# A feature-crossing tower: the layer-3 contraction in two row halves, and a transposed copy with its two inner dimensions exchanged

## The chip, the cores and the metric

The kernel runs on one core of one Trainium2 chip. The metric is the device time of one execution in microseconds. Before the change the median of 3 runs is 769.75 us (769.1 to 770.2).

## What the reference computes

For 512 samples, 40 fields each look up a row of 16 numbers in a table of their own: e is (512, 40, 16). Three crossing layers follow, each of width 128, and then a small tower:

```python
x = x0                                            # (b, 40, 16), fields m, place d
for k in (k0, k1, k2):                            # k: (128, width of x, 40)
    x = jnp.einsum('bhd,bmd,ohm->bod', x, x0, k)  # (b, 128, 16)
    outputs.append(jnp.sum(x, axis=-1))           # (b, 128)
z = jnp.concatenate(outputs, axis=1)              # (b, 384)
h = jnp.concatenate([z, dense_ctx], axis=1)       # (b, 400)
h = jnp.maximum(h @ W_top1 + b_top1, 0.0)         # 512 wide
h = jnp.maximum(h @ W_top2 + b_top2, 0.0)         # 256 wide
y = h @ W_top3
```

Of the third layer only the sum over the place d is wanted. So it can be had by first contracting x2 with x0 over the place, G[b, h, m] = sum over d of x2[b, h, d] x0[b, m, d], and then z3[o, b] = sum over h, m of k2[o, h, m] G[b, h, m]. That first step is the contraction that the change touches.

## The kernel before

**Tiling.** The samples come in 4 tiles of 128. A tile has 128 x 16 = 2048 pairs (sample, place); they are worked in 4 chunks (`CHUNKS`, index q) of 512 pairs, and a chunk in 4 groups (`NG`, index n) of 128 pairs, which are 8 samples (`GB`) of 16 places. Each group has 10 blocks of 4 fields. So a tile has 160 slots (`TSLOTS`, index k; s is the slot within a chunk, 0 to 39).

**Layer 2, the bulk (L720).** In each slot TensorE (PE) multiplies the 128 pairs of the group by the weights of 4 fields (512 columns) in three matmuls of a high and low split, into one of the PSUM banks 0 to 3. What comes out is multiplied by x0 of the pair and field and added up over the fields: in every second slot ("Y") by VectorE (DVE, L609, L613), in the others ("Z") by ScalarE (ACT, L452) into `tmp_z`, which GpSimd (POOL, L355) adds. At the fourth slot of the next group VectorE adds the partial sums into `x2t` (L582).

**The contraction (`contract`, L689 to L697).** In the slots 7, 17, 27 and 37 of each chunk (`AT_G`) TensorE contracts the group before over the place. `x2t` holds 128 rows, one for each (sample, place), and is the stationary operand. The moving operand `diag` has the same 128 rows and, for each of 8 samples, 41 columns: the 40 fields and a column of ones (from `mask`). It is filled only where the row belongs to the sample; elsewhere it is zero. That is one fp32 matmul of 128 rows and 8 x 41 = 328 columns into bank 7 (`MISC`), and ScalarE copies it out into `gsb` (`contracted`, L425 to L427). It runs 65 times. The eight DMAs of `spread` (L309 to L314) write the blocks of `diag` from `x0t`.

**Layer 3 (`layer3`, L699 to L703).** For the 128 samples of a tile, 40 small matmuls add up z3 in bank 5 (`L3_BANK`), 5 in each of the slots 29 to 36 of the last chunk; ScalarE copies z3 out afterwards (L462). For the last tile they stand in the tail of the program (L797).

**Turning the input (`turn` L653, `took_turned` L406).** The gathered rows of the next tile are split in three bf16 parts. In the slots 31 and 34 of chunk q = 2 (`AT_TURN`) TensorE transposes them, 8 places a time (`DT`), into bank 7: the bank then holds (place, sample). ScalarE copies them into `x0s`, in which the place is innermost (sample, place). The copy's access pattern walks place outside, sample inside: it reads PSUM in one run, and writes 2-byte numbers 32 bytes apart. Bank 7 has one user at a time: a later user waits in `bank_free` (L649) for ScalarE's count `s_took` of copies out. At the start of the program the same copies stand in two pieces, 256 elements and 768 elements a partition.

**The order** is written out by hand: every engine runs the same list of slots, what stands in which slot is set by the constants at L64 to L73, and the engines are tied by semaphores alone. The first three tiles are a hardware loop, the last tile and the tail stand behind it. The tail starts the tower's first layer: `top1(i, 0)` has 128 rows, `top1(i, 3)` has the 16 rows of the dense inputs.

## Time and profile before

| | |
|---|---|
| median of 3 runs | 769.75 us |
| the profiled execution | 771.99 us |
| its span (first to last instruction) | 770.2 us |
| mean granted TensorE clock | 0.984 of full speed |
| busy: PE, PE weight loads, DVE, ACT, POOL | 89%, 63%, 73%, 62%, 65% |

The profile's rows name engine, line, operation and operands. PE is the stream of matmuls, PEld the weight loads that run beside it. The end of a matmul is modelled and reaches into the next one, so the time that a matmul takes on a busy PE is read from one start to the next, or from the chain of waits, and not from its own duration. An fp32 matmul leaves two records, a float32r or bf16 matmul one. Busy shares are means over the span; in the first ~77 us the core loads weights and gathers, and layer 2 has not begun.

### The profile page before, as it was taken

Reading aid. Unit: us, or ns where it says so; the run is one execution under the profiler, and the core shown is the slowest. Engines: PE = TensorE matmul, PEld = TensorE weight load, DVE = VectorE, ACT = ScalarE, POOL = GpSimd, SP = SyncE. Lnnn points to the kernel's source line nnn. Section 1 sums busy time; section 2 is a strip of 40 time slices with the busy share of each in tenths; the row PEclk is TensorE's granted clock in tenths of the full one; section 3 lists DMA queues with packets and bytes.
Section 4 is the critical chain, followed back from the end, with each engine's and each line's share of the span. In section 5 each row is a group of like instructions: output and inputs, shape, how many; then the busy total and the mean of one; then the engine's idle time right before and its main releaser. Section 6 shows DMA issues by size and latency. Waiting matters only on the chain.

```text
span 770.2 us, 16395 instructions
## 1 busy us (share of the span) xinstructions
PE 687.8 (89%) x2827; PEld 486.1 (63%) x2827; DVE 563.4 (73%) x1510; ACT 480.1 (62%) x1437; POOL 498.4 (65%) x430
## 2 busy tenths in 40 slices
PE   0047999998899899998898999997999999999998
PEld 0033676765678677765677676764677777777763
DVE  3103789898684889988684988987876898989900
ACT  2005567678863676778754676778756676768712
POOL 6775588893674788883673888983774565655600
PEclk9997999999999999999999999999999999999999
DMA  8400202120120303030110303030210211110000
GB/s 311 120 6 10 82 20 81 21 89 11 43 58 6 92 12 94 8 95 5 57 43 6 96 7 95 12 91 3 75 26 27 70 38 58 47 49 2 0 2 0
DMA packets 34541, 37.93 MB, mean 49 GB/s; under 512 B 17549, under 2 KB 20781, under 8 KB 34166
## 3 DMA queue, kind: packets, MB, share of 16 engines
q1 hardware_dynamic: 28982, 35.31, 14.3%
q0 software_dynamic: 5440, 1.40, 2.0%
q14 instruction: 89, 0.73, 0.3%
q8 instruction: 30, 0.49, 0.3%
HBM read 9.56 MB, written 0.00 MB: 12 GB/s over the span
## 4 chain that ended last, share of the span: by engine, by line
PE 75%; issue 8%; POOL 5%; DVE 4%; ACT 4%; DMA 1%; DVEq 1%; SPq 0%; POOLq 0%; ACTq 0%
PE ps L720 50%; PE ps L686 12%; POOL emb L344 5%; PE ps L701 5%; PE ps L695 4%; DVE acc L613 3%; ACT x0s L408 2%; PE ps L788 2%; ACT tmp_z L452 1%; PE ps L812 1%; DMA v<-u 1%; DVEq L245 1%; PE ps L657 0%; DVE parts L551 0%; DVE p L555 0%
## 5 line engine op out<-in xcount | busy, mean ns | idle before, releaser
L355 POOL TENSOR_TENSOR acc<-acc,tmp_z 128x512 f32<-128x512 f32 x256 | 331.7, 1296 | 189.8 <-ACT tmp_z L452 174.2
L452 ACT ACTIVATE tmp_z<-ps,x0t 128x128 f32<-128x128 f32 x1024 | 294.7, 374 | 135.6 <-PE ps L720 113.5
L613 DVE SCALAR_TENSOR_TENSOR acc<-ps,x0t,acc 128x128 f32<-128x128 f32 x1152 | 326.1, 343 | 60.6 <-PE ps L720 46.2
L720 PE MATMUL ps<-k1h,x1h 128*128 128x512 f32 x640 | 307.7, 481 | 8.4 <-DVE acc L613 4.8
L720 PE MATMUL ps<-k1l,x1h 128*128 128x512 f32 x640 | 254.0, 397 | 0.0
L720 PE MATMUL ps<-k1h,x1l 128*128 128x512 f32 x640 | 253.3, 396 | 0.0
L344 POOL DMA_INDIRECT emb<-in_tbl,ids_now x170 | 166.5, 980 | 45.3 <-issue 21.0
L720 PEld LDWEIGHTS ps<-k1h,x1h 128*128 128x128 f32 x640 | 121.0, 189 | 73.6 <-DVE acc L613 35.8
L720 PEld LDWEIGHTS ps<-k1l,x1h 128*128 128x128 f32 x640 | 121.5, 190 | 41.1 <-issue 18.6
L720 PEld LDWEIGHTS ps<-k1h,x1l 128*128 128x128 f32 x640 | 121.2, 189 | 29.7
L686 PE MATMUL ps<-p,k0w 120*128 120x512 f32 x224 | 117.5, 606 | 2.2 <-DVE p L555 2.0
L582 DVE TENSOR_REDUCE x2t<-acc 128x128 f32<-128x768 f32 x65 | 100.0, 1539 | 15.7 <-DVE acc L613 12.5
L452 ACT ACTIVATE acc<-ps,x0t 128x128 f32<-128x128 f32 x256 | 73.4, 369 | 47.0 <-PE ps L720 46.6
L555 DVE TENSOR_TENSOR p<-ps,v 120x512 f32<-120x512 f32 x105 | 72.2, 688 | 6.4 <-DMA v<-u 3.0
L695 PE MATMUL ps<-diag,x2t 128*128 128x328 f32 x130 | 49.9, 466 | 9.2 <-ACT x0s L408 7.3
L609 DVE TENSOR_SCALAR acc<-ps,x0t 128x128 f32<-128x128 f32 x128 | 38.9, 345 | 21.6 <-PE ps L720 19.6
L426 ACT COPY gsb<-ps 128x328 f32<-128x328 f32 x65 | 49.2, 756 | 8.2 <-PE ps L695 6.3
L686 PEld LDWEIGHTS ps<-p,k0w 120*128 120x128 f32 x224 | 42.2, 193 | 17.4 <-DVE p L555 7.0
L756 PE MATMUL ps<-k1h 128*128 128x512 f32 x30 | 9.2, 478 | 48.9 <-ACT parts L399 48.9
L701 PEld LDWEIGHTS ps<-gsb,k2w 128*128 128x128 f32 x320 | 40.3, 191 | 5.3 <-issue 3.0
L701 PE MATMUL ps<-gsb,k2w 128*128 128x128 f32 (+1 forms) x320 | 40.7, 278 | 0.0
L695 PEld LDWEIGHTS ps<-diag,x2t 128*128 128x128 f32 x130 | 23.6, 192 | 25.7 <-issue 12.1
(50 smaller groups left out, 206.5 us busy)
## 6 DMA issues: line engine op xcount, KB each, us to landing
v<-u SPq DMA_DIRECT2D x315, 80.0 KB
emb<-in_tbl,ids_now POOLq DMA_INDIRECT x170, 2.7
k1raw<-in_k SPq DMA_DIRECT2D x1, 2560.0 KB, 12.5
k2w<-in_k SPq DMA_DIRECT2D x1, 2560.0 KB, 18.8
diag<-x0t SPq DMA_DIRECT2D x128, 10.0 KB
w<-in_W_top SPq DMA_DIRECT2D x1, 768.0 KB, 20.2
consts<-in_consts SPq DMA_DIRECT2D x1, 564.0 KB, 4.1
w<-in_W_top SPq DMA_DIRECT2D x1, 512.0 KB, 19.9
```

Source lines behind the costliest of these rows:

```text
L344: nc.gpsimd.indirect_dma_start(emb[:, m * D:(m + 1) * D], None, t_[f"tbl_{m}"], bass.IndirectOffsetOnAxis(ap=ids_now[:, m:m + 1], axis=0)) ...
L355: nc.gpsimd.tensor_tensor(acc[:, n % 2, ACC:, :], acc[:, n % 2, ACC:, :], tmp_z[:, (adds(k) - 1) % TMP_RING, :, :], ALU.add).then_inc(s_ad ...
L426: nc.scalar.copy(gsb[:, :, place * GB:(place + 1) * GB].rearrange("p m b -> p b m"), ps[:, MISC, 0:GB * (M + 1)].rearrange("p (b m) -> p b ...
L452: last_ = nc.scalar.activation(out[:, r, :], ps[:, k % BLK_BANKS, r * H:(r + 1) * H], ACT.Copy, scale=x0t[:, q % 2, n, m:m + 1])
L555: nc.vector.tensor_tensor(p1[:, at % P1_RING, :], straight, shifted, ALU.mult).then_inc(s_p1, 1)
L582: nc.vector.tensor_reduce(x2t[:, slot, :], acc[:, slot, :, :].rearrange("p r h -> p h r"), AX.X, ALU.add).then_inc(s_x2t, 1)
L609: nc.vector.tensor_scalar(out, src, factor, None, ALU.mult).then_inc(s_y4, 1)
L613: nc.vector.scalar_tensor_tensor(out=out, in0=src, scalar=factor, in1=out, op0=ALU.mult, op1=ALU.add).then_inc(s_y4, 1)
L686: nc.tensor.matmul(ps[:, ACC1, :], k0w[:, i, :], p1[:, (K1B * q + i) % P1_RING, :], start=(i == 0), stop=(i == K1B - 1)).then_inc(s_mm1, 1)
L695: nc.tensor.matmul(ps[:, MISC, 0:GB * (M + 1)], x2t[:, (g - 1) % 2, :], diag[:, q % 2, n, :, :].rearrange("p b m -> p (b m)"), start=True, ...
L701: mm = nc.tensor.matmul(ps[:, bank, 0:n], k2w[:, m, :], gsb[:, m, 0:n], start=(m == 0), stop=(m == M - 1))
L720: mm = nc.tensor.matmul(ps[:, k % BLK_BANKS, :], x_[:, q % 2, cols], w_[:, R * b:R * (b + 1), :].rearrange("p m o -> p (m o)"), start=(i = ...
```

## The change

The contraction is made of two matmuls: one has the rows 0 to 63 (the first 4 samples of the group), the other the rows 64 to 127. Each has 4 x 41 = 164 columns, the first into bank 6 and the second into bank 7; `diag` and `mask` are half as wide. ScalarE still copies the 328 numbers out in one instruction, which now spans the two banks. A new semaphore `s_half` counts the first half. Since bank 6 is used in every contraction and was layer 2's `U1_BANK`, the banks of `U1` and layer 3 are exchanged, layer 3 runs 6 fields a slot and ends in slot 35, and the contraction of slot 37 waits for its copy out (`s_z3`). In the tail the waits `s_y4` and `s_z4` come earlier. And the copy into `x0s` walks sample outside, place inside.

```diff
--- before.py
+++ after.py
@@ -28,6 +28,8 @@
 CH = 512
 CHUNKS = D * P // CH
 GB = P // D
+HALVES = 2
+HB = GB // HALVES
 NG = CH // P
 TG = NG * CHUNKS
 DT = 8
@@ -70,8 +72,8 @@
 AT_TURN = (31, 34)
 AT_SPLIT = 22
 AT_L3 = 29
-L3_STEP = 5
-AT_L3_END = AT_L3 + M // L3_STEP
+L3_STEP = 6
+AT_L3_END = AT_L3 + -(-M // L3_STEP)
 
 FIRST = 32
 WARM = 30
@@ -156,8 +158,8 @@
         acc = sb("acc", [P, 2, ACC + R, H])
         tmp_z = sb("tmp_z", [P, TMP_RING, R, H])
         x2t = sb("x2t", [P, 2, H])
-        diag = sb("diag", [P, 2, NG, GB, M + 1])
-        mask = sb("mask", [P, GB])
+        diag = sb("diag", [P, 2, NG, HB, M + 1])
+        mask = sb("mask", [P, HB])
         gsb = sb("gsb", [H, M + 1, P + LAG])
         k1h = sb("k1h", [H, M, H], F32R)
         k1l = sb("k1l", [H, M, H], F32R)
@@ -189,9 +191,9 @@
 
 
         ps = ctx.enter_context(nc.psum_tensor("ps", [P, 8, CH], F32))
-        ACC1, L3_BANK, U1_BANK, MISC = 4, 5, 6, 7
+        ACC1, U1_BANK, L3_BANK, MISC = 4, 5, 6, 7
         V_BANKS = (5, 6)
-        H1_BANKS, H2_BANKS, Y_BANK = (4, 5, 6, 0), (1, 2), 3
+        H1_BANKS, H2_BANKS, Y_BANK = (4, 5, 0, 6), (1, 2), 3
 
         def sem(name):
             return ctx.enter_context(nc.semaphore(name))
@@ -223,6 +225,7 @@
         s_rest = sem("s_rest")
         s_part1 = sem("s_part1")
         s_parts = sem("s_parts")
+        s_half = sem("s_half")
         s_misc = sem("s_misc")
         s_took = sem("s_took")
         s_p1 = sem("s_p1")
@@ -311,7 +314,7 @@
                 wait_alone(sp, s_took, picked)
                 for b in range(GB):
                     rows = slice(b * D, (b + 1) * D)
-                    sp.dma_start(diag[rows, slot, :, b, 0:M], x0t[rows, slot, :, :]).then_inc(s_diag[slot], 16)
+                    sp.dma_start(diag[rows, slot, :, b % HB, 0:M], x0t[rows, slot, :, :]).then_inc(s_diag[slot], 16)
 
             def load_ids(rows, t):
 
@@ -391,7 +394,7 @@
                 nc.scalar.copy(k1h[:, m, :], k1raw[:, m, :]).then_inc(s_k1h, 1)
 
             emb_dm = emb[:, :].rearrange("p (m d) -> p d m", m=M)
-            x0_db = x0s[:, :].rearrange("p (b d) -> p d b", d=D)
+            x0_bd = x0s[:, :].rearrange("p (b d) -> p b d", d=D)
 
             def split0(t, part=2):
                 act.wait_ge(s_gather, gathered(t)) if part else act.wait_ge(s_first, FIRST * 16)
@@ -405,8 +408,8 @@
 
             def took_turned(i, bank, b, s):
 
-                nc.scalar.copy(x0_db[:, i * DT:(i + 1) * DT, b],
-                               ps[0:XK, bank, :].bitcast(BF16)[:, 0:DT * P].rearrange("p (d b) -> p d b", d=DT)[:, :, b]
+                nc.scalar.copy(x0_bd[:, b, i * DT:(i + 1) * DT],
+                               ps[0:XK, bank, :].bitcast(BF16)[:, 0:DT * P].rearrange("p (d b) -> p b d", d=DT)[:, b, :]
                                ).then_inc(s, 1)
 
             def took_u1(c, bank, value):
@@ -423,8 +426,9 @@
                                ps[:, MISC, 0:NG * M].rearrange("p (n m) -> p n m", m=M)).then_inc(s_took, 1)
 
             def contracted(place):
-                nc.scalar.copy(gsb[:, :, place * GB:(place + 1) * GB].rearrange("p m b -> p b m"),
-                               ps[:, MISC, 0:GB * (M + 1)].rearrange("p (b m) -> p b m", b=GB)).then_inc(s_took, 1)
+                nc.scalar.copy(gsb[:, :, place * GB:(place + 1) * GB].rearrange("p m (a b) -> p a b m", a=HALVES),
+                               ps[:, L3_BANK:MISC + 1, 0:HB * (M + 1)].rearrange("p a (b m) -> p a b m", b=HB)
+                               ).then_inc(s_took, 1)
 
             def lead_x1(c, slot):
 
@@ -478,6 +482,7 @@
 
 
                             wait_alone(act, s_z2, t + (BASE + (g == TG - 1 and not last)))
+                            wait_alone(act, s_half, t * TG + (BASE + g + 1))
                             wait_alone(act, s_misc, value)
                             place = g + 1 if last else (g + 1) % TG
                             contracted(place)
@@ -499,6 +504,7 @@
 
 
             end = misc_count(TILES - 1, CHUNKS - 1, "G", NG - 1, True)
+            act.wait_ge(s_half, BASE + TILES * TG + 1)
             act.wait_ge(s_misc, end + 1)
             contracted(TG + 1)
             act.wait_ge(s_took, end + 1)
@@ -526,7 +532,7 @@
                 nc.vector.memset(buf, 0.0).then_inc(s_zero, 1)
             dve.wait_ge(s_mask, 16)
             for i in range(2):
-                nc.vector.tensor_copy(diag[:, i, :, :, M], mask[:, :].unsqueeze(1).to_broadcast([P, NG, GB])
+                nc.vector.tensor_copy(diag[:, i, :, :, M], mask[:, :].unsqueeze(1).to_broadcast([P, NG, HB])
                                       ).then_inc(s_zero, 1)
             dve.wait_ge(s_zero, 5)
             dve.wait_ge(s_k0, 32)
@@ -643,7 +649,7 @@
 
         @block.tensor
         def _(pe):
-            for s in (s_misc, s_mm1, s_blk, s_l3):
+            for s in (s_misc, s_half, s_mm1, s_blk, s_l3):
                 pe.sem_inc(s, BASE)
 
             def bank_free(value):
@@ -692,9 +698,11 @@
                 pe.wait_ge(s_x2t, x2t_value)
                 pe.wait_ge(s_diag[q % 2], spread_count(t, q))
                 bank_free(value)
-                nc.tensor.matmul(ps[:, MISC, 0:GB * (M + 1)], x2t[:, (g - 1) % 2, :],
-                                 diag[:, q % 2, n, :, :].rearrange("p b m -> p (b m)"),
-                                 start=True, stop=True).then_inc(s_misc, 1)
+                for half in range(HALVES):
+                    rows = slice(half * HB * D, (half + 1) * HB * D)
+                    nc.tensor.matmul(ps[:, L3_BANK + half, 0:HB * (M + 1)], x2t[rows, (g - 1) % 2, :],
+                                     diag[rows, q % 2, n, :, :].rearrange("p b m -> p (b m)"),
+                                     start=True, stop=True).then_inc((s_half, s_misc)[half], 1)
 
             def layer3(bank, n, fields):
                 for m in fields:
@@ -731,7 +739,7 @@
 
                             pe.wait_ge(s_z3, t + BASE)
                             pe.wait_ge(s_took, misc_count(t, q, "G", (AT_L3 - 1) // BLOCKS, last))
-                        mm = layer3(L3_BANK, P, range((s - AT_L3) * L3_STEP, (s - AT_L3 + 1) * L3_STEP))
+                        mm = layer3(L3_BANK, P, range((s - AT_L3) * L3_STEP, min(M, (s - AT_L3 + 1) * L3_STEP)))
                         if s == AT_L3_END - 1:
                             mm.then_inc(s_l3, 1)
                     for at, what, i in misc_items(q, last):
@@ -747,6 +755,9 @@
                             bank_free(value)
                             turn(i, MISC, s_misc)
                         if what == "G":
+                            if q == CHUNKS - 1 and at >= AT_L3_END and not last:
+
+                                pe.wait_ge(s_z3, t + (BASE + 1))
                             contract(t, g, t * TG + (BASE + g + 1), value)
 
 
@@ -791,13 +802,13 @@
                 top1(i, 0, start=True)
                 top1(i, 3)
             contract(TILES - 1, TG, BASE + TILES * TG + 1, end + 1)
+            pe.wait_ge(s_y4, BASE + TILES * R * NY)
+            pe.wait_ge(s_z4, BASE + TILES * NZ)
             top1(2, 0, start=True)
             top1(2, 3)
             pe.wait_ge(s_took, end + 1)
             layer3(MISC, P + LAG, range(M)).then_inc(s_misc, 1)
 
-            pe.wait_ge(s_y4, BASE + TILES * R * NY)
-            pe.wait_ge(s_z4, BASE + TILES * NZ)
             top1(3, 0, start=True)
             top1(3, 3)
             pe.wait_ge(s_z2, BASE + TILES)
@@ -855,7 +866,7 @@
     consts[0:XK, COPIES:COPIES + M] = m_of[:, None] == fields[None, :]
     consts[:, COPIES + M:] = np.eye(P)
     a["consts"] = consts
-    a["mask"] = (np.arange(P)[:, None] // D == np.arange(GB)[None, :]).astype(np.float32)
+    a["mask"] = (np.arange(P)[:, None] // D % HB == np.arange(HB)[None, :]).astype(np.float32)
     return {k: np.ascontiguousarray(v) for k, v in a.items()}
```

What moves on TensorE at a contraction (here the one in slot 7 of a chunk inside the tile loop). `diag,x2t` is the contraction, `k1h,x1l` the last matmul of the slot's block, `k1h,x1h` the first of the next. Before:

```order
L720 MATMUL ps<-k1h,x1l 128x512
L692 REGISTER_ALU
L651 REGISTER_ALU [waits s_diag0,s_x2t]
L695 MATMUL ps<-diag,x2t 128x328 [waits s_took]
L715 REGISTER_ALU
L720 MATMUL ps<-k1h,x1h 128x512 [waits s_y4]
```

and now:

```order
L728 MATMUL ps<-k1h,x1l 128x512
L698 REGISTER_ALU
L657 REGISTER_ALU [waits s_diag0,s_x2t]
L703 MATMUL ps<-diag,x2t 128x164 [waits s_took]
L703 MATMUL ps<-diag,x2t 128x164
L723 REGISTER_ALU
L728 MATMUL ps<-k1h,x1h 128x512 [waits s_y4]
```

One matmul of 328 columns has become two of 164; their place in the row is the same, and nothing stands between the two.

The end of layer 3 in the last chunk of a tile, on TensorE, now (`gsb,k2w` is layer 3, `p,k0w` layer 1 of the next chunk):

```order
L709 MATMUL ps<-gsb,k2w 128x128 x4
L723 REGISTER_ALU
L728 MATMUL ps<-k1h,x1h 128x512 [waits s_y4]
L728 MATMUL ps<-k1l,x1h 128x512
L728 MATMUL ps<-k1h,x1l 128x512
L725 REGISTER_ALU
L728 MATMUL ps<-k1h,x1h 128x512 [waits s_z4]
L728 MATMUL ps<-k1l,x1h 128x512
L728 MATMUL ps<-k1h,x1l 128x512
L760 REGISTER_ALU
L698 REGISTER_ALU [waits s_z3]
L703 MATMUL ps<-diag,x2t 128x164 [waits s_took,s_diag1,s_x2t]
```

The last 4 of layer 3's matmuls stand two blocks ahead of the contraction of slot 37; before, 5 stood one block ahead of it and there was no wait for `s_z3` at it.

The two copies into `x0s` on ScalarE in the tile loop, before:

```order
L408 COPY x0s<-ps 120x8x128 [waits s_misc]
L245 REGISTER_ALU
L245 REGISTER_ALU [waits s_blk]
L452 ACTIVATE tmp_z<-ps,x0t 128x128 [waits s_add]
L452 ACTIVATE tmp_z<-ps,x0t 128x128 x3
L475 REGISTER_ALU
L408 COPY x0s<-ps 120x8x128 [waits s_misc]
```

and now:

```order
L411 COPY x0s<-ps 120x128x8 [waits s_misc]
L248 REGISTER_ALU
L248 REGISTER_ALU [waits s_blk]
L456 ACTIVATE tmp_z<-ps,x0t 128x128 [waits s_add]
L456 ACTIVATE tmp_z<-ps,x0t 128x128 x3
L479 REGISTER_ALU
L411 COPY x0s<-ps 120x128x8 [waits s_misc]
```

The place of the copies is the same; only the shape of the walk is another, 128 runs of 8 for 8 runs of 128.

## Rows read from the trace of the kernel before

**Rows 1.** The page: chain of work that ended last, shares by engine and line.
```profile
PE 75%; issue 8%; POOL 5%; DVE 4%; ACT 4%; DMA 1%; DVEq 1%; SPq 0%; POOLq 0%; ACTq 0%
```

**Rows 2.** Chain of waits, 300 to 320 us: start us, us, what.
```profile
300.53 2.79 PE ps L720 x12
...
304.19 0.55 PE ps L695 x2
```

**Rows 3.** What PE waited for: us in total, times, longest us.
```profile
PE ps L695 <- ACT x0s L408: 7.3, 3, 2.4
PE ps L657 <- ACT x0s L408: 4.9, 3, 1.6
...
PE ps L662 <- ACT x0s L408: 1.5, 1, 1.5
```

**Rows 4.** Timeline of PE, 180 to 206 us: start, us, line, operation, [idle before].
```profile
191.68 0.66 PE L657 MATMUL ps<-ident_b,parts 128*120 128x128 bf16 x8 [1.65 <-ACT x0s L408]
...
196.92 1.46 PE L695 MATMUL ps<-diag,x2t 128*128 128x328 f32 x2 [2.43 <-ACT x0s L408]
```

**Rows 5.** Timeline of ACT, same stretch.
```profile
187.04 4.58 ACT L408 COPY x0s<-ps 120x1024 bf16<-120x1024 bf16 x1 [0.17 <-PE ps L657]
...
192.37 4.50 ACT L408 COPY x0s<-ps 120x1024 bf16<-120x1024 bf16 x1
```

**Rows 6.** Chain of waits behind the second copy, first and third tile.
```profile
196.92 1.46 PE ps L695 x2
198.38 2.99 PE ps L720 x9
...
534.44 2.17 PE ps L720 x9
```

**Rows 7.** Stretches: us, busy of PE, PEld, DVE, ACT, POOL, granted clock, DMA.
```profile
198.40:200.20 1.80, 1.80 (x5) 1.41 (x5) 1.43 (x3) 1.46 (x5) 1.62 (x2) 0.50 0.02 5
200.20:202.00 1.80, 1.80 (x9) 1.39 (x9) 1.22 (x6) 1.05 (x5) 0.91 (x1) 0.99 0.00 0
```

**Rows 8.** ACT by line and shape: busy us, mean ns, idle before.
```profile
L426 ACT COPY gsb<-ps 128x328 f32<-128x328 f32 x65 | 49.2, 756 | 8.2 <-PE ps L695 6.3 <-ACT z L463 0.8
L408 ACT COPY x0s<-ps 120x1024 bf16<-120x1024 bf16 x6 | 27.2, 4534 | 0.5 <-PE ps L657 0.5
...
L399 ACT CAST parts<-emb 128x640 bf16<-128x640 f32 x3 | 4.0, 1319 | 0.0
...
L408 ACT COPY x0s<-ps 120x256 bf16<-120x256 bf16 x2 | 2.3, 1342 | 1.4 <-PE ps L657 1.4
L404 ACT CAST parts<-rest 128x640 bf16<-128x640 f32 x3 | 2.2, 724 | 8.3 <-DVE rest L546 8.3
```

**Rows 9.** Chain of waits at the start of the work, 58 to 66 us.
```profile
60.94 2.31 ACT x0s L408 x2
```

**Rows 10.** Timeline of PE in the tail, windows cut so that each record stands alone.
```profile
730.79 0.59 PE L788 MATMUL ps<-z,w 128*128 128x512 f32 x1
731.22 0.59 PE L788 MATMUL ps<-z,w 128*128 128x512 f32 x1
731.74 0.69 PE L788 MATMUL ps<-dense,w1d 16*128 16x512 f32 x1
732.27 0.59 PE L788 MATMUL ps<-dense,w1d 16*128 16x512 f32 x1
732.79 0.70 PE L788 MATMUL ps<-z,w 128*128 128x512 f32 x1
```

**Rows 11.** Chain of waits in layer 3 of the first tile.
```profile
231.38 1.11 PE ps L701 x10
```

**Rows 12.** Timeline of ACT and PE, end of the first tile.
```profile
242.59 0.60 ACT L433 CAST x1h<-ps 128x512 fp32r<-128x512 f32 x1
246.22 0.28 ACT L462 COPY z<-ps 128x128 f32 x1
...
244.78 0.71 PE L695 MATMUL ps<-diag,x2t 128*128 128x328 f32 x2
```

## The prediction, made before the changed kernel was run

> **What bounds the kernel now.** I began with the chain of the page: 75% of the span is TensorE, and no other engine has more than 5% [rows 1]. Next I read the chain of waits in a quiet stretch, to see whether TensorE has slack there. It has none: the chain is matmul behind matmul, 12 of layer 2 in 2.79 us, and each contraction stands in it with 0.55 us [rows 2]. So what a contraction gains or loses is gained or lost once for each of the 65. Then the list of what TensorE waited for: the largest wait once the tiles run is for ScalarE's copy into `x0s`, 7.3 us ahead of a contraction and 4.9 us ahead of the second transpose, three times each [rows 3]. The timeline puts them in slots 34 and 37 of the third chunk, idle 1.65 and 2.43 us [rows 4], while ScalarE is in two copies of 4.5 us each [rows 5]. The change works on both: it lengthens or shortens a link of the chain that recurs 65 times, and it shortens a copy behind which TensorE stands still.
>
> **The copy into x0s.** Before, 256 elements take 1342 ns and 1024 take 4534 ns [rows 8]: 4.16 ns an element, the price of 2-byte writes 32 bytes apart. Now the writes come in runs of 8 numbers, and it is the read of PSUM that jumps, by 256 bytes. No row shows such a read. Bounds: with nothing to pay it is a contiguous cast (640 elements, 724 ns [rows 8]), for 1024 elements 1.16 us. If the read costs what the write did it stays 4.5 us; if a part of the write's price stays too, 4.5 us plus the 0.95 us by which the strided read below exceeds the contiguous one over 1024 elements, 5.5 us. The nearest row is the cast of the same engine that reads with a jump and writes contiguously, 640 elements in 1319 ns [rows 8]: 1319 x 1024/640 = 2.11 us, which I take.
>
> What 2.11 us does: the first copy begins at 187.04 [rows 5] and ends at 189.15; TensorE comes for the second transpose at 191.68 - 1.65 = 190.03 [rows 4]: no wait. The transposes take some 0.5 us, the second copy ends at 192.6. TensorE needs 194.49 - 191.68 = 2.81 us from there to the contraction (194.49 is 196.92 less the idle 2.43), so it comes at 192.84: no wait either. Both go, 4.9 + 7.3 = 12.2 us [rows 3]. With them goes what the clock cost behind the longer one. In the first tile the contraction and the 9 matmuls after the gap take 1.46 + 2.99 = 4.45 us; the same work takes 0.55 + 9 x 2.79/12 = 2.64 us in the quiet stretch [rows 2, 6]. The granted clock is 0.50 there, the lower of the two levels (1.2 GHz), and 0.99 behind it [rows 7]. The second tile reads like the first; in the third, 9 matmuls take 2.17 us at once [rows 6], so nothing was lost. That is 2 x 1.8 = 3.6 us. What is late next is the chunk's edge: ScalarE's `x1h` and VectorE's `x1l` behind the second copy come about when TensorE wants them, for which I leave 0.4 us a tile. Sum: 12.2 + 3.6 - 1.2 = 14.6 us. At the start, two copies of 256 stand on the path with 2.31 us [rows 9]; at 2.06 ns an element plus a little each takes 0.6 us: 1.1 us less. The two copies of 768 are hidden by layer 1 and bring nothing. Together the copies bring 15.7 us. A copy of 1.16 us brings hardly more, since the waits are gone by then; one of 4.5 us brings nothing; one of 5.5 us costs about 2 us a tile, 6 us.
>
> The trace shows that the write with a jump is dear. The Trainium skill (SBUF — State Buffer, Specifications) adds a rule that speaks against the new walk: SBUF has lines of 16 bytes and needs two hits or more in a line for its full rate, and PSUM has lines of 8 bytes. By it the new write fills a whole line in each run and is cheap, but every read opens a new PSUM line. That the read is then as dear as the write was is the third rival below; no row here shows it.
>
> **The contraction.** It had two passes (an fp32 matmul leaves two records) of 328 columns, 0.55 us together [rows 2], so 0.275 us a pass. Now it has four passes of 164 columns, 0.1375 us each by the same rate. Laid end to end that is 0.55 us again. A gain needs the two halves to run beside each other, which they can since they have other rows of the array and other banks. Inside, the work then takes between 0.275 us (both halves fully beside each other) and 0.41 us (only the first half's second pass lies beside the second half's first, since matmuls go in order). The weight loads may widen that: layer 3's matmuls, of 128 columns, follow each other at 1.11/10 = 0.111 us [rows 11], and four such loads in a row are 0.44 us. I take the middle of the first two, 0.34 us.
>
> Against that stands the change of shape of the array, and the tail shows it. Two passes of 128 rows follow each other at 0.43 us (730.79, 731.22). Then comes the matmul of 16 rows: it starts 0.52 us after the pass ahead, and its own second pass 0.53 us after it, though each of these passes has 512 columns like the others; the next of 128 rows starts again 0.52 us later [rows 10]. So at each change of the row count 0.09 us are lost ahead of the first record and 0.10 us behind its start: 0.19 us, what a drained array and a weight load in the open would cost. In the contraction the row count changes twice, 128 to 64 and back to layer 2's 128: 0.38 us. Bounds: 0 (64 rows don't behave as 16 did) to 0.38 us. I take 0.38 us, since the rows show it at every change.
>
> Per contraction: 0.38 + 0.34 - 0.55 = +0.17 us; 65 times, 11.1 us more. The ends are 0.38 + 0.275 - 0.55 = +0.105 (6.8 us) and, with nothing overlapped, +0.38 (24.7 us); without a loss at the change of rows, 0 to -0.275 us.
>
> The rule of the Trainium skill here (TensorEngine Tiling (Array Packing), Key Properties) is that a change of the tiling mode drains the engine, while different tiles work in parallel within one mode. The trace bears out its first half for 16 rows by the 0.09 us; its second half no row shows. With the first half left out the sum would be 11.1 - 24.7 = 13.6 us lower; with the whole rule and full overlap it would be 11.1 - 6.8 = 4.3 us lower.
>
> **The rest.** ScalarE's copy out has 328 numbers as before, 756 ns [rows 8], and one more wait; ScalarE has 4% of the chain against TensorE's 75% [rows 1], so it costs nothing. Without that cover 65 waits of some 0.1 us would be 6.5 us; behind ScalarE's instruction stand the Z blocks, for which TensorE waits four slots later. The half-size `diag`: the same eight DMAs of the same size, on the same queue. Layer 3 in seven slots for eight: the same 40 matmuls. The new wait for `s_z3` in slot 37: layer 3 now ends in slot 35, and ScalarE, done with its cast at 243.2, is idle until 245 while the contraction comes at 244.78; the copy of 0.28 us fits into that [rows 12]. Without that cover it would be some 0.5 us in each of 3 tiles. In the tail the earlier waits are fulfilled when `x2t` is. All this: 0.
>
> **Sum.** Against the profiled execution of 771.99 us: -15.7 + 11.1 = -4.6, so 767.4 us. That execution lies 2.2 us above the median of 769.75; there the forecast is 765.1 us. Its own range, from full overlap to one pass beside another and with 1.5 us for the copies: 760 to 770.
>
> **Rivals.**
> 1. No loss at the change of rows. Against it: all four changes read in the tail show it; for it: none of them is to 64 rows, and a set of 64 rows is half the array. Then the contraction costs 0 to -0.14 us: 0 to -9 us, and with the copies 769.75 - 15.7 - (0 to 9) = 745 to 754, say 750.
> 2. Slower: the halves don't run beside each other. TensorE keeps matmuls in order, and the first pass of the second half may have to wait for its weights behind two other loads; then the interior is 0.48 to 0.55 us and each contraction +0.31 to +0.38. Over 65 that is +20.2 to +24.7, less 15.7: 774.2 to 778.8, say 777. The point from which it decides is a contraction of 0.55 + 15.7/65 = 0.79 us; above it the change loses.
> 3. The copy doesn't get faster, since the read of PSUM takes the place of the write. For it: neither engine of this trace reads PSUM with a jump, so nothing tells. Then 769.75 + 11.1 = 781.
> 4. The change doesn't do what it says: the halves run as full-height matmuls with the rest of the rows idle. Then there is neither a change of shape nor overlap, the contraction stays at 0.55 us, and only the copies count: 754.
>
> **Chances.** The forecast 0.38; rivals 1 and 4 together 0.22; rival 2 0.30; rival 3 0.10. A measurement of this kernel can tell 0.2%, 1.5 us, from no change. The forecast's own range is faster for three quarters and within 0.2% for the rest: faster 0.28 + 0.22 = 0.50; within 0.2%, 0.10 and some 0.03 from the lower edge of rival 2: 0.13; slower 0.27 + 0.10 = 0.37. The range 749 to 779 leaves out the fast half of rival 1, and rival 3: under 0.2.
>
> **What would show it.** The copy of 1024 elements at about 2.1 us, and no wait of TensorE for `x0s`: the first term; at 4.5 us rival 3. The contraction's link in the chain of a quiet stretch, 0.55 us before: 0.72 us is the forecast, unchanged is rival 4, less is rival 1, above 0.79 us is rival 2. The two halves' records starting within 0.2 us of each other would show the overlap. The forecast is wrong if chunks without transposes, all TensorE in the chain, don't get longer by 4 x 0.17 = 0.7 us, or if another wait takes the place of those for `x0s`.

## The result, and the profile after

The median went from 769.55 us (4 runs) to 756.89 us (4 runs, 755.89 to 758.1): a ratio of 0.9835 (0.982 to 0.985), 12.7 us faster. The forecast was 765.1 us. The direction was right and the time lies in the range, but the gain is more than twice the 4.6 us forecast. The profiled execution took 757.5 us with a span of 755.7 us; before it was 771.99 and 770.2 us.

The page of the kernel after, its engines (busy us, share of the span, instructions) and the chain's shares by engine:

```profile
PE 684.7 (91%) x2957; PEld 479.9 (64%) x2957; DVE 561.4 (74%) x1510; ACT 454.5 (60%) x1437; POOL 498.8 (66%) x430
...
PE 76%; issue 8%; POOL 8%; DVE 4%; ACT 1%; DMA 1%; DVEq 1%; POOLq 0%; SPq 0%; ACTq 0%
```

TensorE still makes up the chain, as in [rows 1]; ScalarE has gone from 4% of it to 1%.

What PE waited for in the kernel after once the tiles run, and its wait for `x0s` at the start (us in total, times, longest us):

```profile
PE ps L728 <- DVE acc L619: 5.8, 13, 1.8
PE ps L663 <- DVE parts L557: 4.9, 4, 2.2
PE ps L728 <- issue: 2.7, 3, 2.0
...
PE ps L668 <- ACT x0s L411: 0.5, 1, 0.5
```

Of the three waits for `x0s` in [rows 3] the two of the tile loop are gone; the third, at the start, is 0.5 us for 1.5 us. ACT by line and shape of the kernel after (busy us, mean ns, idle before):

```profile
L429 ACT COPY gsb<-ps 128x328 f32<-128x328 f32 x65 | 49.4, 760 | 8.7 <-PE ps L703 8.7
...
L411 ACT COPY x0s<-ps 120x1024 bf16<-120x1024 bf16 x6 | 6.1, 1012 | 1.7 <-PE ps L663 1.7
```

The copy of 1024 elements takes 1012 ns for 4534 ns, the copy out 760 ns for 756 ns [rows 8]. The chain of waits of the kernel after in a quiet stretch, 286 to 306 us (start us, us, what):

```profile
294.71 0.86 PE ps L692 x2
295.57 0.48 PE ps L703 x4
296.05 2.99 PE ps L728 x12
299.04 0.86 PE ps L692 x2
299.89 2.80 PE ps L728 x12
```

Here one must read two lines together. The contraction's own piece is 0.48 us, less than the 0.55 us of [rows 2]. But the 12 matmuls of layer 2 behind it take 2.99 us, and the same 12 behind layer 1 take 2.80 us. So the contraction costs 0.48 + 2.99 - 2.80 = 0.67 us: 0.12 us more than before. A chunk without transposes, all TensorE in the chain, is 0.32 to 0.35 us longer than before; 0.7 us were forecast.

The PE timeline of the kernel after shows where it goes (start us, us, line, operation, [idle before]):

```profile
188.13 0.40 PE L728 MATMUL ps<-k1h,x1l 128*128 128x512 f32 x1
188.45 0.55 PE L703 MATMUL ps<-diag,x2t 64*128 64x164 f32 x4
188.93 0.50 PE L728 MATMUL ps<-k1h,x1h 128*128 128x512 f32 x1
189.27 0.40 PE L728 MATMUL ps<-k1l,x1h 128*128 128x512 f32 x1
```

and of the kernel before, at such a contraction:

```profile
284.81 0.39 PE L720 MATMUL ps<-k1h,x1l 128*128 128x512 f32 x1
285.05 0.71 PE L695 MATMUL ps<-diag,x2t 128*128 128x328 f32 x2
285.44 0.56 PE L720 MATMUL ps<-k1h,x1h 128*128 128x512 f32 x1
285.83 0.41 PE L720 MATMUL ps<-k1l,x1h 128*128 128x512 f32 x1
```

Layer 2's matmuls follow each other at 0.23 us. From the last one ahead of the contraction to the contraction it is 188.45 - 188.13 = 0.32 us now: 0.09 us more than that pace. Behind it a single step can't be compared with the pace: before, too, the first of layer 2's matmuls and the next are 0.39 us apart. From the start of the contraction to the second of layer 2's matmuls it is 189.27 - 188.45 = 0.82 us now and 285.83 - 285.05 = 0.78 us before: 0.03 or 0.04 us more. Together that is the 0.12 us.

The whole difference of the two profiled executions, taken slot by slot from the starts of layer 2's matmuls, is 14.5 us. The first layer 2 matmul comes at 72.5 us for 77.1 us: 4.6 us. Around the x0s copies of the three tiles 6.0, 6.0 and 4.7 us are gained. The contractions give part of it back, and from the last contraction on the kernel after is 3.1 us later than before, since its tail ran longer at the lower clock (below).

### The profile page after: what moved, and what is told of

It is laid out like the page before. It is cut to its first block, busy times and chain, and to the rows that moved or that the text cites. A ratio compares the mean times of both kernels' runs of the same rounds, so it can differ in the third digit from the quotient of the medians.

```text
span 755.7 us, 16727 instructions
## 1 busy us (share of the span) xinstructions
PE 684.7 (91%) x2957; PEld 479.9 (64%) x2957; DVE 561.4 (74%) x1510; ACT 454.5 (60%) x1437; POOL 498.8 (66%) x430
## 3 DMA queue, kind: packets, MB, share of 16 engines
q1 hardware_dynamic: 28982, 35.30, 14.5%
## 4 chain that ended last, share of the span: by engine, by line
PE 76%; issue 8%; POOL 8%; DVE 4%; ACT 1%; DMA 1%; DVEq 1%; POOLq 0%; SPq 0%; ACTq 0%
PE ps L728 52%; PE ps L692 12%; POOL emb L347 6%; PE ps L709 5%; DVE acc L619 3%; PE ps L703 3%; POOL acc L358 2%; PE ps L799 2%; PE ps L823 1%; ACT tmp_z L456 1%; PE ps L663 1%; DVEq L248 1%; DVE parts L557 0%; DVE p L561 0%; DMA v<-u 0%
## 5 line engine op out<-in xcount | busy, mean ns | idle before, releaser
L728 PE MATMUL ps<-k1h,x1h 128*128 128x512 f32 x640 | 299.8, 468 | 10.4 <-DVE acc L619 5.8
L728 PEld LDWEIGHTS ps<-k1l,x1h 128*128 128x128 f32 x640 | 121.4, 190 | 37.7 <-issue 18.4
L692 PE MATMUL ps<-p,k0w 120*128 120x512 f32 x224 | 115.5, 596 | 2.0 <-DVE p L561 2.0
L709 PEld LDWEIGHTS ps<-gsb,k2w 128*128 128x128 f32 x320 | 42.5, 201 | 5.7 <-issue 3.7
L709 PE MATMUL ps<-gsb,k2w 128*128 128x128 f32 (+1 forms) x320 | 42.8, 289 | 0.0
L703 PEld LDWEIGHTS ps<-diag,x2t 64*128 64x128 f32 x260 | 19.9, 186 | 32.1 <-issue 30.0
L767 PEld LDWEIGHTS ps<-k1h 128*128 128x128 f32 x30 | 6.9, 233 | 50.4 <-issue 48.8
```

The costliest lines, as they stand in the source:

```text
L692: nc.tensor.matmul(ps[:, ACC1, :], k0w[:, i, :], p1[:, (K1B * q + i) % P1_RING, :], start=(i == 0), stop=(i == K1B - 1)).then_inc(s_mm1, 1)
L703: nc.tensor.matmul(ps[:, L3_BANK + half, 0:HB * (M + 1)], x2t[rows, (g - 1) % 2, :], diag[rows, q % 2, n, :, :].rearrange("p b m -> p (b m)"),
L709: mm = nc.tensor.matmul(ps[:, bank, 0:n], k2w[:, m, :], gsb[:, m, 0:n], start=(m == 0), stop=(m == M - 1))
L728: mm = nc.tensor.matmul(ps[:, k % BLK_BANKS, :], x_[:, q % 2, cols], w_[:, R * b:R * (b + 1), :].rearrange("p m o -> p (m o)"), start=(i = ...
```

## Experiments

### The two parts alone

The new walk in the kernel before:

```diff
-            x0_db = x0s[:, :].rearrange("p (b d) -> p d b", d=D)
+            x0_bd = x0s[:, :].rearrange("p (b d) -> p b d", d=D)
...
-                nc.scalar.copy(x0_db[:, i * DT:(i + 1) * DT, b],
+                nc.scalar.copy(x0_bd[:, b, i * DT:(i + 1) * DT],
...
```

> The kernel before with the new walk of the copy into x0s and nothing else; the contraction stays one matmul of 128 rows. Theory A (the two changes of row count cost more than the overlap gives: the link of a contraction went from 0.55 to about 0.67 us): this kernel is faster than the changed one, 747 to 752 us, and its groups keep their 0.55 us. Rival B (the contraction in halves is neutral or a gain, and the whole 12.7 us are shared by both edits): 757 us or more.

Measured: 753.01 us (6 runs, 747.29 to 755.77), ratio 0.9761 (0.9729 to 0.9793); by the ratio 18.4 us less (15.9 to 20.9).

The opposite, the kernel after with the old walk:

> The changed kernel with the old walk of the copy into x0s: halves, banks, layer 3 in seven slots and the waits as changed. Theory A: slower than before by what the contractions cost where TensorE is in the chain, about 0.11 us each, less those that a stall behind the copy absorbs, and some in the tail: 774 to 779 us. Rival B: 770 us or less.

Measured: 774.45 us (8 runs, 772.22 to 782.52), ratio 1.0082 (1.0049 to 1.0115): 6.3 us more (3.8 to 8.8). What PE waited for in it:

```profile
PE ps L703 <- ACT x0s L411: 7.3, 3, 2.5
...
PE ps L663 <- ACT x0s L411: 5.0, 3, 1.7
```

Both waits stand as in [rows 3], so the walk alone removed them. The parts add up: 6.3 - 18.4 = -12.1 us, and both together gave -12.7 us. The gain is the walk's; the two halves cost, with all that came with them: banks, layer 3 in seven slots, the waits.

### Why a contraction costs 0.12 us more

The kernel after without the first half of the contraction:

```diff
...
-                for half in range(HALVES):
+                for half in (1,):
```

> The changed kernel without the first half of every contraction (4 of 8 samples of a group are left out); the wait of ScalarE for it goes too. Theory A (the halves run fully beside each other, so the second is free): time and the gap between the blocks around a contraction the same as in the changed kernel within 0.02 us. Rival C (part of the second half comes behind the first): each contraction is 0.07 to 0.14 us shorter, the whole 4 to 9 us faster.

Measured: 757.52 us (4 runs), ratio 0.9833 (0.981 to 0.9856), the same as with both halves. Its chain of waits in the quiet stretch:

```profile
295.59 0.47 PE ps L701 x2
296.06 2.99 PE ps L726 x12
```

One half costs what two cost. In the records of the kernel after the two halves of one contraction start together (us from the span's start, one pass a row):

```
load  304.884  304.890  304.992  304.999
mult  304.885  304.892  305.129  305.135
```

The first pass of the second half starts 7 ns behind the first pass of the first half, and the second pass 6 ns. They run wholly beside each other. The page "TensorE: Matmul & The Clock Gate" of the Trainium skill (Part 3, The mechanism and Measured speedup vs the span model) has about 4 ns between the starts of matmuls on different rows; the records show 7 ns here.

The kernel after with two matmuls of 128 rows and 164 columns each, which have no change of the row count (each sums over all the rows, so the contraction is another one):

```diff
-                    rows = slice(half * HB * D, (half + 1) * HB * D)
+                    rows = slice(0, P)
```

> The changed kernel in which both matmuls of a contraction take all 128 rows (each then sums both halves of the group): four passes of 164 columns, no change of row count. Theory A: the passes lie end to end, 4 x 0.137 = 0.55 us as one matmul of 328 columns had, with no 0.19 us at either side, so about 0.12 us less a contraction than the changed kernel: 750 to 754 us. Rival D (the loss at a contraction is that of a second matmul with its weights, not of the row count): as slow as the changed kernel or slower, 757 to 765 us.

Measured: 751.92 us (4 runs), ratio 0.9756 (0.9729 to 0.9783), which is the walk's own ratio. Its chain of waits:

```profile
294.31 0.56 PE ps L703 x4
294.87 2.79 PE ps L728 x12
```

With the full height there is no gain inside (0.56 us) and no loss outside (2.79 us). So the price goes with the change of the row count. The records above show its four places, against a pace of 0.23 us for layer 2 and 0.1375 us for a pass of 164 columns. Layer 2's last matmul ahead starts at 304.559: 0.33 us to the contraction, 0.09 us more. The contraction's second pass starts 0.24 us behind its first: 0.11 us more. Layer 2's first matmul behind starts at 305.365, 0.24 us behind that pass: 0.10 us more. The next starts at 305.701, 0.34 us on: 0.10 us more. That is 0.19 us or a little more at each of the two changes, some 0.40 us together. The overlap gives back 0.275 us, and 0.12 us are left.

The rule that a change of the tiling mode drains TensorE (the Trainium skill, TensorEngine Tiling (Array Packing), Key Properties) agrees with the 0.09 and 0.10 us that are lost ahead of the first record of each new shape, here for 64 rows. The 0.11 and 0.10 us behind it are about one weight load (0.111 us between layer 3's matmuls [rows 11]) that nothing covers; that it is this load was not tested. The rule's other half, that tiles work in parallel, is borne out by the run with one half.

### How much copy time the tiles can hide

The first experiment with the copy made once more into an unused tensor ahead of the real one, so that ScalarE holds the bank for 2.0 us:

```diff
...
+                            for j in range(1):
+                                at = (i * 1 + j) * DT * P
+                                nc.scalar.copy(spare[0:XK, at:at + DT * P].rearrange("p (b d) -> p b d", d=DT),
+                                               ps[0:XK, MISC, :].bitcast(BF16)[:, 0:DT * P].rearrange("p (d b) -> p b d", d=DT))
```

> The kernel with the new walk only, where each copy into x0s of the tile loop is made twice, once into spare memory: bank 7 is held for 2.0 us, the time that the prediction gave the copy, in place of 1.0. Theory A (the copy pays only until TensorE no longer waits for it, so between 1 and 2 us it is worth nothing): within 0.5 us a tile of the kernel with the new walk alone, no wait of TensorE for x0s. Rival B (part of the gain above the forecast came from the copy being 1.0 and not 2.1 us): each tile longer by 1 us or more, 3 us in all.

Measured: 753.51 us (4 runs), ratio 0.9798 (0.9765 to 0.983), whose interval overlaps that of the single copy; no wait for `x0s` in the tile loop. In the profiles a tile is some 0.5 us longer behind the copies than with one copy. The same with `range(3)`, so four copies, 4.0 us:

> As the one before, with each copy made four times: bank 7 is held for 4.0 us where the old walk held it for 4.5. Theory A: the waits of TensorE for x0s are back, about 0.5 us shorter each than the 1.65 and 2.43 us of before, with the drop of the clock behind the longer one in some tiles: 3 to 5 us a tile, 9 to 15 us slower than the new walk alone. Rival E (the old walk cost something beside the time it held the bank, as by keeping the memory from others): less than 6 us slower.

Measured: 763.66 us (4 runs), ratio 0.9897 (0.9861 to 0.9933), and the waits are back:

```profile
PE ps L700 <- ACT x0s L409: 5.6, 3, 1.9
...
PE ps L662 <- ACT x0s L409: 2.5, 3, 0.8
```

Right behind the copies they add 3.0, 3.0 and 3.2 us a tile against the double copy, of the 4 us by which a tile's two copies are longer. So the tiles have room for copies of 2 us and somewhat more; below that a faster copy brings little, and at 4.0 us most of what is added is paid. Holding the bank for 4.0 us costs 10.7 us by the medians against the single copy, although the walk is the new one: most of what the old walk cost was the time for which it held the bank.

### The start

The kernel after with the old walk for the copies ahead of the tile loop alone:

```diff
+                nc.scalar.copy(x0_db[:, i * DT:(i + 1) * DT, b],
...
-                took_turned(i, i, slice(0, CH // D), s_x0s)
+                took_old(i, i, slice(0, CH // D), s_x0s)
...
```

> The changed kernel with the old walk for the four copies at the start of the program and the new one in the tiles. Theory A (the start gains the 1.5 us by which its two short copies are shorter, and what else differs there is the clock, which falls or does not at the gap ahead of the transposes): 1 to 3 us slower than the changed kernel, 758 to 760 us. Rival F (the start's whole 4.6 us of the two profiles belong to the walk): 4 us or more slower, 761 us or more.

Measured: 759.2 us (5 runs, 756.78 to 761.82), ratio 0.9864 (0.9838 to 0.9889): 2.3 us above the kernel after by the medians, where the intervals of the two ratios overlap, so that it is not clear of the noise. ACT timeline of the kernel after:

```profile
60.55 0.82 ACT L411 COPY x0s<-ps 120x256 bf16<-120x256 bf16 x2 [1.14 <-PE ps L663]
```

The two copies take 0.82 us for 2.31 us [rows 9]: 1.5 us. The rest of the 4.6 us that the profiles differ by at the start goes with the clock. These are stretches of the kernel after (us, busy of PE, PEld, DVE, ACT, POOL, granted clock, DMA):

```profile
63.00:67.00 4.00, 3.64 (x11) 1.73 (x11) 2.33 (x5) 1.53 (x3) 2.84 (x3) 1.00 0.12 16
67.00:72.00 5.00, 3.92 (x10) 1.21 (x8) 2.29 (x4) 0.59 (x1) 3.79 (x4) 1.00 0.12 15
```

and of the kernel before:

```profile
63.00:67.00 4.00, 3.38 (x9) 1.30 (x10) 1.38 (x2) 2.82 (x4) 2.99 (x4) 0.50 0.08 9
67.00:72.00 5.00, 5.00 (x10) 2.22 (x9) 1.87 (x3) 4.89 (x2) 3.78 (x4) 0.65 0.16 21
```

The granted clock is 1.00 (2.4 GHz) after and 0.50 (1.2 GHz) before. It is not a property of the kernel: in the profiles of the walk alone and of the halves alone the first of these stretches reads 0.50 too.

### Taking the clock out of the comparison

In all the kernels without filling TensorE stands idle for about 1 us ahead of the last contraction, and in most of their profiles it then works at the lower clock; in those of the doubled and the fourfold copy it doesn't, behind the same idle time. Stretches of the kernel after:

```profile
718.00:722.00 4.00, 3.68 (x7) 1.50 (x8) 0.27 (x1) 1.02 (x2) 0.00 (x0) 0.53 0.00 0
722.00:725.00 3.00, 3.00 (x9) 1.83 (x8) 0.00 (x0) 0.00 (x0) 0.00 (x0) 0.50 0.00 0
725.00:735.00 10.00, 10.00 (x69) 10.00 (x69) 0.00 (x0) 0.00 (x0) 0.00 (x0) 0.83 0.01 2
```

Layer 3 of the tail takes 12.65 us there and 10.07 us in the profile of before; with the walk alone it is 12.15 us, so the halves aren't the reason. Filling such gaps with matmuls whose result nobody reads shows how much of the numbers goes with the clock. The walk alone with 7 more matmuls at the start and 6 ahead of the last contraction:

```diff
-WARM = 30
+WARM = 37
+FILL = 6
...
+            for i in range(FILL):
+                nc.tensor.matmul(ps[:, H1_BANKS[2], :], k1h[:, 0, :], k1h[:, 0:R, :].rearrange("p m o -> p (m o)"),
+                                 start=True, stop=True)
             contract(TILES - 1, TG, BASE + TILES * TG + 1, end + 1)
```

> The kernel with the new walk only, with 37 for 30 matmuls in the warm-up at the start and 6 matmuls without a use ahead of the last contraction, so that TensorE idles less before it: theory A (what spreads the new walk's runs from 747 to 756 us and slows the tail is the clock at half after these gaps): 745 to 750 us, with the last contraction and layer 3 of the tail at full clock. Rival G (the clock falls elsewhere or for other reasons, and the filling only delays the work behind it): 752 us or more.

Measured: 747.81 us (5 runs, 747.26 to 751.09), ratio 0.9717 (0.9689 to 0.9744). A second measurement of the same kernel, on another chip, served as the control of a later comparison:

> The control on the same chip: the kernel with the new walk and filled gaps, unchanged. Both theories: 746 to 749 us.

Measured: 746.97 us (5 runs, 746.3 to 749.94), ratio 0.9716 (0.9687 to 0.9745). Its PE timeline in the tail, from the first of the two:

```profile
711.63 1.66 PE L795 MATMUL ps<-k1h 128*128 128x512 f32 x6
713.12 0.71 PE L696 MATMUL ps<-diag,x2t 128*128 128x328 f32 x2
...
715.68 10.07 PE L702 MATMUL ps<-gsb,k2w 128*128 128x144 f32 x80
```

The six fill 1.5 us in which TensorE would wait, the contraction takes 0.55 us up to the next start for 1.12 us before, and the granted clock over the whole span is 1.000, for 0.984 in the profile of the walk alone.

The same filling in the kernel after (the fillers write the bank of layer 3, and wait for ScalarE's copy out of it):

> The changed kernel with the same filling as the kernel with the new walk and filled gaps (37 matmuls of warm-up, 6 without a use ahead of the last contraction). Both then have a steady clock, so the difference between the two is the contraction's form alone. Theory A (each contraction in halves costs 0.11 us where TensorE is in the chain, none where the last chunk or a chunk's first ten slots wait for something else): 4 to 6 us above 747.8, 752 to 754 us. Rival H (what the halves cost in the plain kernels was the clock's drop, which their changes of row count provoke): 749 us or less.

Measured: 756.15 us (6 runs, 753.54 to 757.86), ratio 0.9816 (0.9786 to 0.9846). That is hardly faster than the kernel after. Against the walk with the same filling it is 8.3 us more by the medians and 7.6 us by the two ratios, whose intervals leave some 3 us either way. The expectation, 752 to 754 us, missed. The halves cost here about what 65 links of 0.12 us make, 7.8 us, where they cost 6.3 us in the first experiment; the two aren't clear of each other.

The same filling in the kernel before:

> The kernel before with the same filling and nothing else. Theory A (the clock's drops at the start and in the tail cost a few us, those behind the copies stay): 764 to 768 us; the first matmul of layer 2 comes about 3 us earlier than the 77.1 us of before. Rival I (the filling brings only what it brought to the new walk's slow runs, and the kernel before already had its clock in the tail): within 1.5 us of before.

Measured: 768.28 us (12 runs, 765.8 to 770.59), ratio 0.9979 (0.9963 to 0.9996): 1.5 us, at the border of the two expectations and nearer to the one without an effect. In the kernel before the filling brings little. In the walk alone it brings 5.2 us by the medians (753.01 to 747.81), 3.4 us by the ratios.

### Where the halves' price lies

I took the starts of layer 2's matmuls around each of the 64 contractions of the tile loop in two profiles that differ in the halves (both with the gaps filled), and the same for the kernel after against the walk alone:

```
                                   change at one contraction, both pairs
first contraction of a chunk     16 times, 0.0 us (one or two outliers in each pair)
the other three, 15 chunks       45 times, +0.12 us (three of them, slot 37 behind layer 3, +0.20)
the other three, last chunk       3 times, 0.0 us
```

So 45 contractions cost 45 x 0.12 = 5.4 us where they stand, 5.6 us with the three that cost more. Why those three do is open; what is new at them is the wait for `s_z3`. The PE timeline shows why the first of a chunk costs nothing. The filled walk, without halves:

```profile
281.65 0.81 PE L696 MATMUL ps<-diag,x2t 128*128 128x328 f32 x2
282.61 0.51 PE L721 MATMUL ps<-k1h,x1h 128*128 128x512 f32 x1
```

and with them:

```profile
284.86 0.40 PE L729 MATMUL ps<-k1h,x1l 128*128 128x512 f32 x1
285.19 0.55 PE L704 MATMUL ps<-diag,x2t 64*128 64x164 f32 x4
286.07 0.50 PE L729 MATMUL ps<-k1h,x1h 128*128 128x512 f32 x1 [0.33 <-DVE acc L620]
```

Without halves layer 2 goes on 0.96 us after the contraction has started, where the work needs 0.55 us: the rest is a wait for VectorE's `acc`, which the drawn end of the matmul covers in part. With halves it is 0.09 us later at the contraction and goes on 0.88 us behind it. The price goes into a wait that stood there before. In the last chunk of the last tile it is the same.

What of the 5.4 us reaches the end depends on what follows. Here the difference of the spans in four kinds of stretch, for three pairs of profiles (us; the stretches run from the second chunk of a tile to the second chunk of the next):

```
                             halves alone   after -        filled:
                             - before       walk alone     halves - none
up to tile 1, chunk 2          -2.19          -1.37          +1.23
tile 1 to 2                    +0.35          +1.24          +2.25
tile 2 to 3                    -0.10          +0.22          +1.84
tile 3 to 4                    +0.46          +0.67          +2.54
rest and tail                  +3.72          +0.98          +0.80
sum                            +2.24          +1.74          +8.66
```

The first row, and in the first pair the last, are mostly the clock at the start and in the tail, which differs from one execution to the next. The 0.98 and 0.80 of the last row are little more than its six contractions that cost something. Each of the three rows between has 12 contractions at 0.12 us, 1.4 us. Of these 0 to 1.2 us are left in the first two pairs: part is swallowed where TensorE would have stood still anyway, at the copies of `x0s` in the first pair and at the edge of the tile loop, and part is hidden by the clock, which fell at one edge in the kernel after and at the other in the walk alone. In the filled pair 0.4 to 1.1 us come on top. In the last of these three rows the 1.1 us don't lie at the edge. They are waits for VectorE in slot 10 of the third and the fourth chunk, 1.8 us longer than without the halves, at a granted clock of 1.00. PE timeline there, with the halves:

```profile
492.79 1.12 PE L693 MATMUL ps<-p,k0w 120*128 120x512 f32 x2 [0.81 <-DVE p L562]
```

In the other two rows the filled pair loses 1.5 and 1.2 us at the edge. PE timeline at the first edge, with the halves:

```profile
236.74 0.40 PE L729 MATMUL ps<-k1h,x1l 128*128 128x512 f32 x1
239.41 0.49 PE L729 MATMUL ps<-k1h,x1h 128*128 128x512 f32 x1 [2.27 <-issue]
```

and without them:

```profile
237.23 0.40 PE L721 MATMUL ps<-k1h,x1h 128*128 128x512 f32 x1
238.85 0.39 PE L721 MATMUL ps<-k1l,x1h 128*128 128x512 f32 x1 [1.22 <-issue]
...
240.75 0.50 PE L721 MATMUL ps<-k1h,x1h 128*128 128x512 f32 x1 [0.56 <-DVE acc L614]
```

TensorE stands still for about 2 us at this edge in both, with the halves in one piece, and then its clock is the lower one. The stretch behind it with the halves, and then the one without:

```profile
240.00:243.00 3.00, 3.00 (x8) 1.94 (x7) 1.13 (x4) 1.00 (x3) 0.89 (x2) 0.50 0.03 8
```

```profile
240.00:243.00 3.00, 2.44 (x10) 1.72 (x10) 2.47 (x8) 2.25 (x10) 1.27 (x2) 1.00 0.20 60
```

The halves come with layer 3 in seven slots, which ends one slot earlier ahead of this edge. Whether that makes the one long pause was tested in the filled walk:

```diff
-L3_STEP = 5
-AT_L3_END = AT_L3 + M // L3_STEP
+L3_STEP = 6
+AT_L3_END = AT_L3 + -(-M // L3_STEP)
...
```

> The kernel with the new walk and filled gaps, with layer 3 in seven slots of 6 fields, as the change has it, in place of eight slots of 5; one matmul a contraction. Theory J (part of the 8.3 us between the filled kernels with and without halves is layer 3's: it ends a slot earlier, so VectorE, which has x1l and z1 to do in slot 36, comes later at the loop's edge, where TensorE then waits): 1 to 1.5 us more at each of the three edges, 2 to 4 us above the control. Rival K (the edges' 2 us belong to the halves or to the clock): within 1 us of the control.

Measured: 746.29 us (5 runs, 746.18 to 747.5), ratio 0.9704 (0.9679 to 0.973), against 746.97 us for the control on the same chip: no loss. Layer 3's seven slots aren't the reason.

Nor do the halves themselves make the pause. The kernel with full height, which has no change of the row count, has the same pause at the same place, and so has the one with a single half, which has one instruction a contraction and no wait for the new semaphore. PE timeline at the first edge with full height:

```profile
239.40 0.49 PE L728 MATMUL ps<-k1h,x1h 128*128 128x512 f32 x1 [2.00 <-issue]
```

The walk alone has a pause of this length too, four slots later, and at the second edge the lower clock came behind it:

```profile
408.90 0.80 PE L720 MATMUL ps<-k1h,x1h 128*128 128x512 f32 x1 [2.21 <-DVE acc L613]
```

So the pause in the first slot comes with something else of the change; the exchange of the banks, the half-wide `diag` and the wait for `s_z3` are left, and none was tried alone. That the lower clock behind it makes up the 0.4 to 0.9 us that come on top in the first two rows is argued from these rows and not tested.

The filled walk, with layer 3 in eight or in seven slots, is the fastest version found: 746 to 748 us, some 10 us below the kernel after.

## Why the prediction was wrong

**The step that failed** is the size of the contraction's term, "Per contraction: 0.38 + 0.34 - 0.55 = +0.17 us; 65 times, 11.1 us more". The halves alone cost 6.3 us (3.8 to 8.8). That is 4.8 of the 8 us by which the forecast missed. It was mis-sized in two places:

- The overlap inside. I took the middle of 0.275 and 0.41 us. The records show the full overlap, 0.275 us, the lower end that I had worked out: +0.105 us a contraction, 0.12 us measured, for the 0.17 us of the sum. The middle of two mechanisms is the price of neither.
- The count. All 65 were charged because two quiet stretches show the contraction in the chain. Only 45 of 64 cost anything where they stand, and part of that is swallowed later. A link that stands in the chain of one stretch may have slack in another, here at the head of each chunk, where the kernel before already spent 0.68 to 0.96 us on a contraction of 0.55 us; I read no chunk's head for it.

65 x 0.12 = 7.8 us would be left with the right overlap alone, and 45 x 0.12 = 5.4 us with the right count too; 6.3 us were measured. The overlap and the count are shown by the records. How the 5.4 us become 6.3 us here and 7.6 us in the filled pair isn't accounted for in full.

**The copies' term** was -15.7 us; measured alone it is -18.4 us (15.9 to 20.9). Another 2.7 us of the miss are here, and by step:

- The copy takes 1.01 us, not 2.11 us. The nearest row was a read of 4-byte numbers with a jump, and the read by 256 bytes doesn't cost what it did. From 256 to 1024 elements it is (1012 - 372)/768 = 0.83 ns an element by the walk alone. This step was wrong, but harmless: the doubled copy of 2.0 us gives 753.51 us, as the text said that a faster copy "brings hardly more".
- The waits of 4.9 and 7.3 us went, and with them the clock behind the second, in two tiles of three: 4.08 + 1.8 = 5.9 us a tile forecast without the reserve, 6.0 measured, and 4.1 in the third tile, 4.7 measured. This step was right.
- The reserve of 1.2 us for `x1h` and `x1l` wasn't needed.
- At the start the copies gave 1.5 us for 1.1 us.

**Right as put down:** the loss at each change of the row count, 0.09 us ahead and 0.10 us behind, twice a contraction, carried over from 16 rows to 64. The copy out costs nothing; the new wait for `s_z3` isn't in the list of waits; nothing else took the place of the waits for `x0s`.

**The rivals.** 1, no loss at the change, falls by the 2.99 us in the chain. (Its price was too small: with the overlap found it would have been -0.275 us a contraction, where the text stops at -0.14.) 2, no overlap, falls by the run with one half, and its point of decision, a contraction of 0.79 us, lies above the 0.67 us found. 3, the read as dear as the write, falls by 1012 ns. 4, full height, falls by the run that makes it so: that gives 0.56 and 2.79 us in the chain and 751.92 us.

**What made the direction right** was that the two terms were priced separately against the same path. The halves were a loss from the start, and the sign of the whole hung on the walk. Both terms missed the same way, so nothing of the one made up for the other; that the time still lies in the range is owed to the width of the range.

## What to carry to other kernels

Splitting a matmul into row halves runs them wholly beside each other, but pays some 0.2 us at each change of the row count, so 0.4 us for going there and back. With 0.27 us to win and full height on both sides it loses. Several such matmuls in a row would share the two changes; no run here tried that. A copy like this one, which turns bf16 data out of PSUM, should write runs and have the jump in the read, and it need only be as fast as the gap it stands in. When a term repeats many times, read its slack in each kind of place where it stands before multiplying, and where two mechanisms give two prices, give each its chance instead of taking the middle.

## What the runs showed of the hardware

- ScalarE's copy of bf16 numbers out of PSUM in steps of 256 bytes ran at 0.83 ns an element, where writing 2-byte numbers 32 bytes apart took 4.16 ns [rows 8]. The Trainium skill (ScalarE: Activation LUTs, Step-by-step: what each stage is for) gives 0.833 ns an element as ScalarE's rate: the slope agrees, so the jump in the read cost nothing here.
- Two fp32 matmuls of 64 rows, each with two passes, start 7 ns apart and cost together what one costs. Each change between 128 and 64 rows costs 0.19 us or a little more.
- After pauses of 1 to 2.3 us TensorE's granted clock read 0.50 in some cases and 1.00 in others: 0.50 behind the 2.27 us above and behind the 0.99 us ahead of the last contraction, 1.00 behind the 1.22 us at the loop's edge. Within the kernel after's one profile the two edges have pauses of 1.84 and 2.00 us, and the clock fell at the first alone. How soon it rose again differed between executions too (layer 3 of the tail, 10.07 or 12.65 us). The spread went with it: the walk alone ran from 747.29 us (mean granted clock 0.998) to 755.77 us (0.984), and with the gaps filled from 747.26 to 751.09 us.
